# Two edits to a two-layer transformer kernel on one core: expert bias tables loaded per expert, and an added matmul in the first batch's maxima

## Chip, cores and metric

One core of a Trainium2 chip runs the whole program in one launch. The metric is device time in microseconds (us); lower is better. Engines by the profile's names: PE is TensorE, PEld its weight loads, DVE VectorE, ACT ScalarE, POOL GpSimd, SP SyncE, which here only issues transfers.

## What is computed

The input x is 8 sequences of 512 tokens, 256 wide. Two layers, each attention and then a feed-forward part, each with a residual sum and a layer norm behind it:

```
x = LN(x + softmax(q k^T / 4 + alibi) v Wout + b)          # 16 heads of 16
x = LN(x + base + shared low-rank + routed low-rank (top 2 of 6))
x = LN(x + linear attention(elu(q)+1, elu(k)+1) Wproj + b)
h1 = gelu(x rw1[e] + rb1[e]);  out_e = h1 rw2[e] + rb2[e]   # e = 0..7, 512 hidden
x = LN(x + shared expert(x) + sum over the top 2 of p_e out_e)
```

The 4096 tokens are 32 tiles of 128. rb1 is 8 x 512 and rb2 8 x 256 numbers (fp32).

## The kernel before

Every engine runs its own program; they meet at semaphores. There are three phases one behind the other: attention_phase (lines 62 to 676), middle_phase, and expert_phase (lines 1426 to 1995).

**Attention.** Softmax needs for each query the maximum of its scores. It is computed a step ahead of the scores: maxima (line 481) multiplies on PE one query block of 128 with all 512 keys into one of three PSUM banks, ps_ring, and row_max (line 624) reduces the bank on DVE to one column. q, k and v are projected into the same ring (job, line 415). A batch is a row of four groups of heads with eight units each; a unit has two maxima, one block of scores (line 452, into ps_sc, four banks), one exponential on ACT (line 586) and every other time a product of probabilities and v (pv, line 437). The first batch has nothing ahead of it, so its first two groups' maxima, 32 matmuls, are made in a stretch of their own. Its order is the list START:

```python
START = ([(0, 0, "qk", w) for w in range(4)] + [(0, 0, "v", 0)] + [(0, u, "max", e) for u in range(UNITS) for e in range(2)]
         + [(1, u, "max", e) for u in range(2) for e in range(2)] + [(0, 0, "mt", 0)]
         + [(1, u, "max", e) for u in range(2, UNITS) for e in range(2)])
```

PE waits before each item until the bank's last user, three items back, has been emptied (start_bank_is_empty, line 193). "mt" turns the collected maxima around and hands them to SP (mrow_load, line 240). Behind it SP issues the twelve stack loads of the second half (line 231) and, in the first row, the load of the next batch's x into xS (x_load, line 244). ACT waits for it in x_high (line 538), between the third and the fourth exponential of the row (X_SPLIT). The weights whi are four blocks of 128x128 for each half of the width, in fp32r; ps_sc bank 3 is first written by scores in the first row.

**Expert phase.** 104 tiles in pairs: 24 tiles with the shared expert (HEAD), 72 with tokens sorted by routed expert, 8 more with the shared expert. A tile n is transposed on PE (transpose_x, line 1704), copied, multiplied (up, line 1712), gets its bias b1 on DVE (add_b1, line 1885), gelu, is transposed again and multiplied (down, line 1728), and gets b2 on DVE (lines 1897 or 1906). b1 and b2 hold a row for each of the eight routed experts and, in place 8, the shared one, each copied to all 128 partitions. Until tile 24 only place 8 is read; at the head of the round q == R0P (12) DVE waits for the tables (line 1956).

SP issues the loads in program order, all into one queue. loads(p) (line 1592) fetches tiles 2p+2 and 2p+3 into xrow, each when PE has transposed the tile two back; it is called for p = 0 to 3 with two 512 KB loads of x3 (line 1585) behind each of the first three calls, each x3 load only when the one before has landed. Then come the fourth pair of tiles, the last x3 load, the two table loads (lines 1620 and 1621), loads(p) for p = 4 to 10, waits for all scatters, and the loads of the sorted tiles out of slots_scratch. Meanwhile GpSimd scatters the tokens to their slots, 64 indirect transfers (line 1666), and adds the shared bias to the last 8 tiles (line 1669).

Of the kernel before, what the change touches and what calls it, by code (L numbers as in the profile page):

```python
# [27 lines left out]
B, L, D = 8, 512, 256  # L28
H, HD = 16, 16
P = 128  # L30
# [31 lines left out]
def attention_phase(nc, ctx, block_ctx, a, ident, waits_carried, arena, io, o_dram, rec_dram, slots_dram, zero_done):  # L62

    def sb(name, shape, dt):
        return ctx.enter_context(nc.sbuf_tensor(name, shape, dt))
# [8 lines left out]
    whi = sb("wqk_hi", [P, KC, 4, P], F32R)  # L74
# [25 lines left out]
    ps_sc = ctx.enter_context(nc.psum_tensor("ps_sc", [P, 4, L], F32))  # L100
# [76 lines left out]
    def start_bank(q, u, kind, arg):  # L177

        return (START.index((q, u, kind, arg)) - len(START)) % RING
# [13 lines left out]
    def start_bank_is_empty(eng, q, u, kind, arg):  # L193

        n = START.index((q, u, kind, arg))
        if n >= RING:
            eng.wait_ge(*emptied_in_start(START[n - RING]))
# [13 lines left out]
    def side(e):  # L211

        return 64 * e
# [200 lines left out]
    def _(pe):  # L414
# [66 lines left out]
        def maxima(b, q, i, e, bank):  # L481

            if i == 0 and e == 0:
                pe.wait_ge(mstack_in[q // 2], 64 * b + 64)
            jj, qt = i // KT, i % KT
            pe.matmul(ps_ring[:, bank, :], qm[side(e):side(e) + SUB + HD, 2 * q + jj, P * qt:P * qt + P],  # L486
                      km[side(e):side(e) + SUB + HD, 2 * q + jj, :], start=True, stop=True).then_inc(mx_ready, 1)

        for q, u, kind, arg in START:
            start_bank_is_empty(pe, q, u, kind, arg)  # L490
            bank = start_bank(q, u, kind, arg)
            if kind == "max":
                maxima(0, q, u, arg, bank)
            else:
                if kind == "qk" and arg == 0:
                    pe.wait_ge(w_parts, 4)
                if kind == "v":
                    pe.wait_ge(v_in, 48)
                job(kind, arg, arg, bank)
# [264 lines left out]
E1, F1 = 8, 512  # L764
# [647 lines left out]
TT = B * KT  # L1412
# [9 lines left out]
R0P, R1P = HEAD // 2, (HEAD + ROUTED) // 2  # L1422
GROUP = 4


def expert_phase(nc, ctx, block_ctx, a, ident, waits_carried, arena, io, w1, w2, gates_all, picks, x3_dram, slots_dram, y_dram, zero_done, w_in,
                 below, tile_no, sort_in, out):

    def sb(name, shape, dt=F32):
        return ctx.enter_context(nc.sbuf_tensor(name, shape, dt))  # L1430

    def sem(name):
        return ctx.enter_context(nc.semaphore(name))

    b1 = arena[:, :].rearrange("p (e f) -> p e f", e=E1 + 1)
    b2 = sb("b2", [P, E1 + 1, D])
# [49 lines left out]
    tables_in = sem("e_tables_in")  # L1486
# [37 lines left out]
    def routed(n):  # L1524
        return HEAD <= n < HEAD + ROUTED
# [41 lines left out]
    @block.sync  # L1567
    def _(sp):

        def x_load(par, src):  # L1570
            sp.dma_start(xrow[:, par, TAG:], src).then_inc(x_in[par], 16)

        def slot_load(par, src):
            sp.dma_start(xrow[:, par, :], src).then_inc(x_in[par], 16)

        def row_tile(t):
            return x3_dram[bass.ds(t * P, P), :]

        for par in range(2):
            x_load(par, row_tile(par))  # L1580
        sp.dma_start(b1[:, E1:, :], a["sb1"].to_broadcast((P, 1, F1))).then_inc(shared_in, 16)
        sp.dma_start(b2[:, E1:, :], a["sb2"].to_broadcast((P, 1, D))).then_inc(shared_in, 16)
        sp.dma_start(row_no[:, :, :], a["row_no"]).then_inc(shared_in, 16)

        def x3_load(c):

            sp.dma_start(x3[:, bass.ds(GROUP * c, GROUP), TAG:],
                         x3_dram.rearrange("(i p) d -> p i d", p=P)[:, bass.ds(GROUP * c, GROUP), :]).then_inc(x3_in, 16)

        x3_load(0)  # L1590

        def loads(p, from_routed, to_routed, base):

            for par in range(2):
                n = 2 * p + 2 + par
                if from_routed:
                    sp.wait_ge(dest_done, n - 2 - HEAD + 1)
                    sp.sem_inc(waits_carried, 1)
                sp.wait_ge(x_full, 2 * p + par + 1)
                if to_routed:  # L1600
                    slot_load(par, slots_dram[bass.ds((n - HEAD) * P, P), :])
                else:
                    x_load(par, x3_dram[bass.ds((n - base) * P, P), :])

        def result_store(g):
            sp.wait_ge(result_done, g + 1)
            sp.dma_start(out[g].rearrange("t p d -> p t d"), got[g][:, :, 0, :]).then_inc(result_out, 16)

        def head_loads(p):
            loads(p, False, False, 0)  # L1610
            for c in range(2):
                sp.wait_ge(x3_in, 16 * (2 * p + c + 1))
                x3_load(2 * p + c + 1)

        with sp.Fori(0, TT // GROUP // 2 - 1) as p:
            head_loads(p)
        loads(TT // GROUP // 2 - 1, False, False, 0)
        sp.wait_ge(x3_in, 16 * (TT // GROUP - 1))
        x3_load(TT // GROUP - 1)
        sp.dma_start(b1[:, 0:E1, :], a["rb1"].to_broadcast((P, E1, F1))).then_inc(tables_in, 16)  # L1620
        sp.dma_start(b2[:, 0:E1, :], a["rb2"].to_broadcast((P, E1, D))).then_inc(tables_in, 16)
        with sp.Fori(TT // GROUP // 2, R0P - 1) as p:
            loads(p, False, False, 0)
        for h in range(2):
            sp.wait_ge(moved[h], 16 * (TT // 2))
        sp.wait_ge(scattered, 16 * TT)
        loads(R0P - 1, False, True, 0)
        loads(R0P, True, True, 0)
        with sp.Fori(R0P + 1, R1P - 1) as p:
            loads(p, True, True, 0)  # L1630
        loads(R1P - 1, True, False, ROUTED)
        loads(R1P, False, False, ROUTED)
        loads(R1P + 1, False, False, ROUTED)
        for p in range(R1P + 2, PAIRS - 1):
            loads(p, False, False, ROUTED)
        for g in range(TT // GROUP):
            result_store(g)
        sp.wait_ge(result_out, 16 * (TT // GROUP))
# [181 lines left out]
    def _(dve):  # L1820
# [64 lines left out]
        def add_b1(n, par, e):  # L1885
            dve.wait_ge(up_full, n + 1)
            if not (isinstance(n, int) and n == 0):
                dve.wait_ge(gelu_done, n)
            dve.tensor_tensor(pre[:, :].rearrange("p (o f) -> p o f", o=1), ps_up[:, par:par + 1, :], b1[:, e, :],  # L1889
                              ALU.add).then_inc(up_free, 1)  # L1890
# [26 lines left out]
        def destination(n, par, p):  # L1917
            dve.wait_ge(x_in[par], 16 * (p + 1))
            dve.sem_inc(waits_carried, 1)
            dve.tensor_copy(share[:, bass.ds(n - HEAD, 1)], xrow[:, par, 1:2])  # L1920
            dve.tensor_copy(dest[:, bass.ds(n - HEAD, 1)], xrow[:, par, 0:1]).then_inc(dest_done, 1)  # L1921
# [30 lines left out]
        def body(p, q, of_tile):  # L1952
            if 1 <= q < R0P:
                dve.wait_ge(x3_in, 8 * p + 8)
            if q == R0P:
                dve.wait_ge(tables_in, 32)
                dve.wait_ge(x3_in, 16 * (TT // GROUP))
            if q == R1P + 1:
                dve.wait_ge(acc_ready, 1)
                dve.wait_ge(y_free, HEAD)  # L1960
            for par in range(2):
                n, nq = 2 * p + par, 2 * q + par
                if routed(nq):
                    destination(n, par, p)
                if nq < TILES:
                    add_b1(n, par, bass.ds(of_tile[2 + par], 1))
                if nq >= 2:
                    if routed(nq - 2):
                        finish_routed(n - 2, par, bass.ds(of_tile[par], 1), nq - 2 < HEAD + 2)
                    elif nq - 2 < HEAD:  # L1970
                        finish_shared(n - 2, par, n - 2)
                    else:
                        finish_last_shared(n - 2, par, n - 2 - ROUTED)
                if R1P + 1 < q < PAIRS:
                    g = 2 * (p - (R1P + 2)) + par
                    if g and par == 0:
                        shifts(g // 2 - 1)
                    mix_group(g)
                    group_statistics(g)
            if q == PAIRS:  # L1980
                dve.wait_ge(y_free, TILES)
                for g in range(2 * (PAIRS - (R1P + 2)), TT // GROUP):
                    mix_group(g)
                    if g % 2 == 0:
                        shifts(g // 2 - 1)
                    group_statistics(g)
                shifts(TT // GROUP // 2 - 1)
            if q == 1:
                expert_table(last)
# [79 lines left out]
```

## Time and profile before

| | us |
|---|---|
| median of 3 runs | 1307.12 (1305.77 to 1308.45) |
| the profiled execution, its own time | 1299.67 |
| its span in the trace | 1298.0 |
| PE busy | 1155.9 (89%) |
| DVE busy | 795.8 (61%) |
| ACT busy | 573.7 (44%) |
| POOL busy | 488.6 (38%) |

The profile is of one execution. Attention lies at 0 to about 480 us of the span, the middle phase up to 814, the expert phase behind it. Each row of a timeline gives start and duration in us, engine, line, operation, output and inputs, how many instructions were merged, and in square brackets the idle time before it and what ended that. PEclk is the granted clock of PE as a share of 2.4 GHz. SPq are transfers that SP issues; their time to landing stands in the view of the transfers.

### The profile page before, as it was taken

What the parts mean: (1) busy time and instruction counts of PE and PEld (TensorE: products, weight loads), DVE (VectorE), ACT (ScalarE), POOL (GpSimd) and SP (SyncE); (2) the same over time, 40 slices, a digit from 0 to 9 for tenths busy, and PEclk for the clock granted to TensorE, in tenths of its full rate; (3) what the DMA queues carried; (4) which work ended last, traced back from release to release, by engine and by line L of the source; (5) the groups of instructions that cost most, each with busy time, mean ns of one, the idle gap of its engine ahead of it and who ended that gap; (6) DMA issues with size and microseconds to landing.
All of it is one profiled execution on the core that took longest, in us unless ns stands there. A gap on an engine that the chain in (4) does not pass through costs nothing. (4 is left out here: it accounts for less than half of the span.)

```text
span 1298.0 us, 24101 instructions
## 1 busy us (share of the span) xinstructions
PE 1155.9 (89%) x6708; PEld 789.1 (61%) x6709; DVE 795.8 (61%) x1995; ACT 573.7 (44%) x897; POOL 488.6 (38%) x463
## 2 busy tenths in 40 slices
PE   4989999999999984799999996769999999999991
PEld 3555555555555543688888875446666666666661
DVE  5777877787777832688888874623444444444466
ACT  3267666666667671233222222213333333333346
POOL 5054545445454354333333110477122222222265
PEclk8599999999999996899999998889999999999996
DMA  9765777969779663432222011573112222222274
GB/s 176 98 110 119 148 143 128 142 129 135 134 124 164 120 166 118 150 88 90 80 86 74 26 51 61 179 268 130 37 54 65 65 65 65 65 65 64 68 255 161
DMA packets 82909, 144.89 MB, mean 112 GB/s; under 512 B 13280, under 2 KB 44128, under 8 KB 82416
## 3 DMA queue, kind: packets, MB, share of 16 engines
q1 hardware_dynamic: 68656, 97.99, 36.8%
q0 software_dynamic: 14208, 46.36, 10.7%
q8 instruction: 22, 0.36, 0.1%
q14 instruction: 23, 0.19, 0.1%
HBM read 66.04 MB, written 44.44 MB: 85 GB/s over the span
## 5 line engine op out<-in xcount | busy, mean ns | idle before, releaser
L630 DVE TENSOR_REDUCE mx<-ps_ring 128x1 f32<-128x512 f32 x512 | 325.5, 685 | 75.6 <-PE ps_ring L486 70.6
L586 ACT ACTIVATE probs<-ps_sc 128x1024 f32<-128x1024 f32 x256 | 255.5, 1025 | 137.9 <-PE ps_sc L464 92.7
L486 PE MATMUL ps_ring<-km,qm 48*128 48x512 f32 x512 | 203.7, 475 | 15.1 <-DVE mx L630 7.2
L1733 PE MATMUL ps_y<-expert_w,hT 128*128 (+1 forms) x832 | 198.7, 382 | 3.7 <-ACT hT L1792 3.7
L1717 PE MATMUL ps_up<-expert_w,xT 128*128 (+1 forms) x416 | 198.4, 600 | 4.0 <-ACT xT L1780 4.0
L379 POOL TENSOR_TENSOR probs<-probs,near_exp 128x512 f32<-128x512 f32 x96 | 122.9, 1281 | 147.9 <-ACT probs L586 147.9
L464 PE MATMUL ps_sc<-qs,ks 64*128 64x256 f32 x1024 | 169.1, 307 | 8.6 <-DMA qs<-mneg 4.9
L486 PEld LDWEIGHTS ps_ring<-km,qm 48*128 48x128 f32 x512 | 98.1, 193 | 128.8 <-DVE mx L630 77.3
L1674 POOL DMA_INDIRECT routed_scratch<-yrow,dest x72 | 69.1, 959 | 258.8 <-DVE dest L1921 196.3
L1733 PEld LDWEIGHTS ps_y<-expert_w,hT 128*128 128x128 f32 x832 | 151.2, 192 | 21.1 <-ACT hT L1792 4.2
L1792 ACT COPY hT<-ps_h 128x512 f32<-128x512 f32 x104 | 60.9, 586 | 181.9 <-PE ps_h L1725 181.9
L448 PE MATMUL ps_o<-probs,v 128*32 128x512 f32 x1024 | 138.1, 611 | 1.6 <-POOL probs L379 1.5
L464 PEld LDWEIGHTS ps_sc<-qs,ks 64*128 64x128 f32 x1024 | 117.5, 190 | 20.5 <-ACT probs L586 12.8
L1889 DVE TENSOR_TENSOR pre<-ps_up,arena 128x512 f32<-128x512 f32 x104 | 71.9, 692 | 80.8 <-PE ps_up L1717 74.5
L1717 PEld LDWEIGHTS ps_up<-expert_w,xT 128*128 128x128 f32 x416 | 71.8, 193 | 55.5 <-issue 50.6
L1897 DVE TENSOR_TENSOR plus_b<-ps_y,b 128x256 f32<-128x256 f32 x72 | 30.6, 425 | 89.9 <-PE ps_y L1733 89.9
L1780 ACT COPY xT<-ps_x 128x256 f32<-128x256 f32 x104 | 38.7, 372 | 105.5 <-PE ps_x L1709 105.5
L1666 POOL DMA_INDIRECT slots_scratch<-x_all,slot x64 | 62.0, 969 | 24.3 <-issue 17.7
L1709 PEld LDWEIGHTS ps_x<-ident,xrow 128*128 128x128 f32 x208 | 29.6, 144 | 68.2 <-issue 53.3
L1786 ACT ACTIVATE hid<-pre 128x512 f32<-128x512 f32 x104 | 65.8, 633 | 4.1 <-DVE pre L1889 4.1
L1725 PE MATMUL ps_h<-ident,hid 128*128 128x128 f32 x416 | 62.9, 274 | 2.0 <-ACT hid L1786 2.0
L1725 PEld LDWEIGHTS ps_h<-ident,hid 128*128 128x128 f32 x416 | 52.4, 142 | 12.8 <-ACT hid L1786 2.2
(237 smaller groups left out, 1705.3 us busy)
## 6 DMA issues: line engine op xcount, KB each, us to landing
slots_scratch<-blank POOLq DMA_DIRECT2D x24, 387.0 KB, 4.3
xrow<-slots_scratch SPq DMA_DIRECT2D x72, 129.0 KB, 2.1
qs<-qkhi SPq DMA_DIRECT2D x64, 128.0 KB, 5.5
ks<-qkhi SPq DMA_DIRECT2D x64, 128.0 KB, 6.3
o_scratch<-oT SPq DMA_DIRECT2D x32, 256.0 KB, 3.4
expert_w<-in_rw_dram POOLq DMA_DIRECT2D x16, 512.0 KB, 4.8
xS<-in_xT_dram SPq DMA_DIRECT2D x8, 512.0 KB, 3.2
xT<-in_xT_dram SPq DMA_DIRECT2D x8, 512.0 KB, 4.1
```

The lines of the kernel that those rows point to most:

```text
L379: pool.tensor_tensor(block, block, near_exp[:, q - 1, kt // 2, :, :], ALU.mult).then_inc(bent, 1)
L448: m = pe.matmul(ps_o[VW * j:VW * j + VW, :].rearrange("p (f c) -> p f c", f=2), v[:, kt, QUAD * q + j, :], probs[:, kt, :, HALF * j:HALF * ...
L464: m = pe.matmul(bank[e][:, jj, :], ks[side(e):side(e) + 64, 2 * q + jj, P * kt:P * kt + P], qs[side(e):side(e) + 64, 2 * q + jj, HALF * f: ...
L486: pe.matmul(ps_ring[:, bank, :], qm[side(e):side(e) + SUB + HD, 2 * q + jj, P * qt:P * qt + P], km[side(e):side(e) + SUB + HD, 2 * q + jj, ...
L586: act.activation(probs[:, kt, f, :], ps_sc[:, 2 * f:2 * f + 2, :].rearrange("p a b -> p (a b)"), ACT.Exp).then_inc(exp_done, 1)
L630: dve.tensor_reduce(mx[:, q % 2, c:c + 1], ps_ring[:, bank, :], AX.X, ALU.max, negate=True).then_inc(mx_done, 1)
L1674: pool.indirect_dma_start(y_dram, bass.IndirectOffsetOnAxis(ap=dest[:, n:n + 1], axis=0), yrow[:, n % 2, :], None).then_inc(y_out[n % 2], 16)
L1717: m = pe.matmul(ps_up[:, par, :], xT[:, k, :], w1[:, e, k, :], start=k == 0, stop=k == KC - 1)
L1725: m = pe.transpose(ps_h[:, par, P * c:P * c + P], hid[:, P * c:P * c + P], ident[:, :])
L1733: m = pe.matmul(ps_y[:, par, 0:D], hT[:, c, :], w2[:, e, c, :], start=c == 0, stop=c == FC - 1)
L1786: act.activation(hid[:, :], pre[:, :], ACT.Gelu).then_inc(gelu_done, 1)
L1889: dve.tensor_tensor(pre[:, :].rearrange("p (o f) -> p o f", o=1), ps_up[:, par:par + 1, :], b1[:, e, :], ALU.add).then_inc(up_free, 1)
```

## The change

Behind each of the 32 maxima of START, PE now also multiplies the first weight block with the four blocks of the same half (128 columns of weights, 512 moving columns), into ps_sc bank 3, where scores later writes anew. Nothing reads the result and no semaphore is raised. In the expert phase the tables are loaded in eight pieces of 256 KB (b1) and 128 KB (b2): piece e is issued behind loads(4 + e) for e = 0 to 6, and piece 7 right behind piece 6. DVE waits at tile 24 for all sixteen transfers.

```diff
             if kind == "max":
                 maxima(0, q, u, arg, bank)
+                pe.matmul(ps_sc[:, 3, :], whi[:, 0, 0, :], whi[:, 0, :, :], start=True, stop=True)
...
         x3_load(TT // GROUP - 1)
-        sp.dma_start(b1[:, 0:E1, :], a["rb1"].to_broadcast((P, E1, F1))).then_inc(tables_in, 16)
-        sp.dma_start(b2[:, 0:E1, :], a["rb2"].to_broadcast((P, E1, D))).then_inc(tables_in, 16)
-        with sp.Fori(TT // GROUP // 2, R0P - 1) as p:
+        def table_load(e):
+            sp.dma_start(b1[:, bass.ds(e, 1), :], a["rb1"][:, bass.ds(e, 1), :].to_broadcast((P, 1, F1))).then_inc(tables_in, 16)
+            sp.dma_start(b2[:, bass.ds(e, 1), :], a["rb2"][:, bass.ds(e, 1), :].to_broadcast((P, 1, D))).then_inc(tables_in, 16)
+
+        first = TT // GROUP // 2
+        assert R0P - 1 - first == E1 - 1
+        with sp.Fori(first, R0P - 1) as p:
             loads(p, False, False, 0)
+            table_load(p - first)
+        table_load(E1 - 1)
...
             if q == R0P:
-                dve.wait_ge(tables_in, 32)
+                dve.wait_ge(tables_in, 32 * E1)
```

## Rows read from the trace of the kernel before

**Rows 1.** The page's slices, 40 of 32.45 us each: granted clock in tenths.

```profile
PEclk8599999999999996899999998889999999999996
```

**Rows 2.** Chain of waits that ended last, in order of time: start, duration, what.

```profile
855.93 15.13 DMA xrow<-x_scratch
...
1239.28 2.96 DMA routed_scratch<-yrow,dest
```

**Rows 3.** Timeline of SP's queue, 850 to 856 us.

```profile
854.10 0.40 SPq L1587 DMA_DIRECT2D x_all<-x_scratch  x1
854.55 0.53 SPq L1620 DMA_DIRECT2D arena<-in_rb_dram  x1
855.12 0.43 SPq L1621 DMA_DIRECT2D b<-in_rb_dram  x1
```

**Rows 4.** Timeline of PE, 854 to 884 us (the up matmul of tile 9 among the transposes).

```profile
854.47 0.44 PE L1709 MATMUL ps_x<-ident,xrow 128*128 128x128 f32 x2 [2.59 <-DMA xrow<-x_scratch]
...
858.63 0.38 PE L1709 MATMUL ps_x<-ident,xrow 128*128 128x128 f32 x2
...
861.01 1.88 PE L1717 MATMUL ps_up<-expert_w,xT 128*128 128x512 f32 x4
871.10 0.69 PE L1709 MATMUL ps_x<-ident,xrow 128*128 128x128 f32 x2 [8.21 <-DMA xrow<-x_scratch]
...
878.18 0.38 PE L1709 MATMUL ps_x<-ident,xrow 128*128 128x128 f32 x2
...
882.28 0.38 PE L1709 MATMUL ps_x<-ident,xrow 128*128 128x128 f32 x2
```

**Rows 5.** Windows of 5 us: length, busy us of each engine, clock, DMA share, GB/s.

```profile
865.00:870.00 5.00, 0.00 (x0) 0.00 (x0) 0.00 (x0) 0.00 (x0) 3.99 (x6) 0.68 0.97 380
870.00:875.00 5.00, 3.90 (x11) 3.08 (x12) 0.00 (x0) 0.37 (x1) 3.82 (x4) 0.50 0.42 148
```

**Rows 6.** Transfers: count, size of each, median us from issue to landing.

```profile
xrow<-x_scratch SPq DMA_DIRECT2D x32, 128.0 KB, 2.3
x_all<-x_scratch SPq DMA_DIRECT2D x8, 512.0 KB, 4.8
...
slots_scratch<-x_all,slot POOLq DMA_INDIRECT x64, 2.9
...
arena<-in_sb_dram SPq DMA_DIRECT2D x1, 256.0 KB, 3.0
...
b<-in_sb_dram SPq DMA_DIRECT2D x1, 128.0 KB, 3.6
```

**Rows 7.** Timelines of GpSimd, SP's queue and DVE, 905 to 937 us.

```profile
907.23 0.96 POOL L1666 DMA_INDIRECT slots_scratch<-x_all,slot  x1 [0.30 <-issue]
...
923.80 4.37 SPq L1574 DMA_DIRECT2D xrow<-slots_scratch  x2
...
934.35 0.42 DVE L1908 TENSOR_TENSOR acc<-x_all,yrow 128x256 f32 x1 [0.26 <-DVE yrow L1906]
```

**Rows 8.** Timelines of PE and DVE in the first batch's start.

```profile
11.93 1.06 PE L425 MATMUL ps_ring<-xlo,wqk_hi 128*128 128x512 f32 x2
...
15.43 0.63 PE L425 MATMUL ps_ring<-xlo,wqk_hi 128*128 128x512 f32 x2
...
40.01 7.89 DVE L630 TENSOR_REDUCE mx<-ps_ring 128x1 f32<-128x512 f32 x13
```

**Rows 9.** A window of 5 us among the maxima of the start.

```profile
30.00:35.00 5.00, 4.80 (x9) 2.17 (x9) 5.00 (x10) 0.00 (x0) 0.00 (x0) 0.56 1.10 124
```

**Rows 10.** Timeline of PE and ACT in the first row, 55 to 66 us.

```profile
55.88 0.79 PE L486 MATMUL ps_ring<-km,qm 48*128 48x512 f32 x1
56.22 1.14 ACT L542 CAST xhi<-xS 128x512 fp32r<-128x512 f32 x2 [3.86 <-DMA xS<-in_xT_dram]
...
58.33 0.79 PE L464 MATMUL ps_sc<-qs,ks 64*128 64x256 f32 x4 [1.66 <-ACT probs L586]
...
64.98 1.03 ACT L586 ACTIVATE probs<-ps_sc 128x1024 f32<-128x1024 f32 x1 [3.08 <-PE ps_sc L476]
```

## The prediction

> **What bounds the kernel now.** I read the page's slices first, then the chain of waits, then the timelines of the stretches that the two edits touch. The slices [rows 1] show TensorE's clock at its upper level (2.4 GHz, granted 1.00) nearly everywhere; the second slice, 32 to 65 us, is at half (1.2 GHz), and slice 27 dips. These two are where the edits lie. The chain [rows 2] is TensorE from one tile to the next through the expert phase, up to the last scatter at 1239 us, with one long foreign piece: 15.13 us from 855.93 us on in which the chain is a load of a token tile (xrow from the scratch of tokens). That load was issued right behind the two table loads, 2 MB and 1 MB, on the same queue [rows 3].
>
> What the load costs is read from the transposes of x, one pair per tile [rows 4]. A tile in its stride takes 4.10 us (878.18 to 882.28). Between the transposes of tiles 9 and 10 it is 12.47 us (858.63 to 871.10), of which TensorE stood still 8.21 by the row, released by the xrow load. The next tile takes 7.08 us: TensorE's last work ended at 861.01 + 1.88 = 862.89, the granted clock averages 0.68 over 865 to 870 us and 0.50 over 870 to 875 [rows 5], so tile 10 is worked at 1.2 GHz.
>
> **Part 1: the tables one expert at a time.** Removed: two issues in front of tile 10's load. Added: sixteen issues, 256 KB and 128 KB for each expert, seven pairs of them behind loads(p) for p = 4 to 10 and the eighth right behind the seventh. Nothing else moves on SP's queue; the loads of tiles 10 to 23 stay in their order.
>
> - The stall. Without the 3 MB in front, tile 10's load has only the last x3 load ahead of it (512 KB, issued 854.10 us, median 4.8 us to landing) [rows 3, 6]. It is issued at about 855.0, after tile 8's transpose, and lands at about 854.1 + 5.5 = 859.6 (an estimate: 4.8 for the x3 load and something for 128 KB more). Tile 10's transpose wants it at 858.63 + 4.10 = 862.73. So 12.47 becomes 4.10: 8.37 us gained. Without the idle time the clock has no reason to fall, so 7.08 becomes 4.10: 2.98 us gained. Sum 11.35 us.
> - The cost of the pieces. A piece of exactly this form is in the trace: the shared expert's rows, 256 KB in 3.0 us and 128 KB in 3.6 us from issue to landing [rows 6]. A piece goes out after the transpose of tile 2p+1, some 3.7 us ahead of the load of tile 2p+4; that load (2.3 us median) is wanted 8.2 - 0.4 = 7.8 us after its issue. The pieces may thus take 3.7 + 7.8 - 2.3 = 9.2 us before they delay a tile, and take about 4 (3.6 and the 0.4 between the issues). The SP issues themselves (0.43 to 0.53 us each [rows 3], say 1.1 us for a pair) lie in SP's waits. I cost them at 0; from below nothing is gained by them, as no one waits for less than the last, and from above a pair would take 6.6 us if its halves had to follow one another (3.0 + 3.6), still under 9.2.
> - What is late next. Two things can be. GpSimd's scatters do not move with the 11.35 us. The last of them goes out at 907.23 us and lands 2.9 us later (median) [rows 6, 7], so SP's wait for all scatters ends at about 910.1. The first load from the slots was issued at 923.80, on tile 22's transpose, and would now be at 912.4: 2.3 us of slack, and 7.8 - 2.3 = 5.5 more in the tile. The second is VectorE's wait for the tables, which asks now for the last pieces; it stands at the head of tile 24's round, behind the accumulation at 934.35 + 0.42 [rows 7], now 923.4. The last two pairs are issued from about 908.3 to 910.5 and need some 4 to 6 us: in by 916.5, 7 us early.
>
> **Part 2: the extra matmul.** 32 matmuls of 128x128 weights with 512 columns, and as many weight loads, one behind each maximum of the first batch. Nobody waits for them and they wait for nobody; what they cost is TensorE's time in front of the next maximum.
>
> - In the stretch of the maxima, 27 to 47 us, VectorE sets the pace: thirteen reductions in 7.89 us, 0.61 us each, back to back [rows 8]. What a 128x128 matmul with 512 columns takes is read from two such pairs in the rows, 1.06 us at 1.2 GHz and 0.63 at 2.4: the 0.43 between them is one matmul's streaming at the lower clock, or two at the upper. Two per reduction are 0.43 us at the upper clock, under 0.61: cost 0. At the lower clock they are 0.86: 0.25 us lost each, 8.0 us for 32. The clock was still up when this stretch began and was lost in it (0.56 on average from 30 to 35 us [rows 9], so it fell at about 30.6), between maxima with pauses behind each; with the pauses half filled I expect it to stay up. I take 0, with 0 and +8.0 as the bounds (a gain is excluded, as VectorE never waits here).
> - What the upper clock buys behind it. The stretch of the maxima buys nothing, being VectorE's. The first row, from 46.5 us on, now runs at 1.2 GHz. But ScalarE stands in it from 52.35 to 56.22 us for the load of the next batch's x [rows 10], which comes down SP's queue behind twelve stack loads and does not hear of TensorE's clock. TensorE works until 55.88 + 0.79 = 56.67 and then waits for the exponential behind that load until 58.33. At the upper clock VectorE's ring holds it: the start's last reduction ends at 40.01 + 7.89 = 47.90 us [rows 8], and the last maximum before the gap needs a bank that comes free seven reductions and a small copy later, 47.9 + 7 x 0.61 + 0.3 = 52.5. With the product of probabilities and v in front and its own matmul TensorE is done at about 53.5 us (an estimate), and then idles 4.8 us. An idle time of that length costs the clock: behind 862.89 us it was gone within 5 us (0.68 over 865 to 870 means that it fell near 866.8, 3.9 us after the last matmul) [rows 4, 5]. So from 58.33 us TensorE works at 1.2 GHz as before, and nothing has been gained: 0.
> - The nearest bound on the other side: if the clock stays up through that gap, the exponential at 64.98 [rows 10] comes earlier. From 58.33 to 64.98 TensorE is busy nearly throughout, so at twice the clock at most 3.3 us; ScalarE's three exponentials of 1.0 us and the pairs' order leave me at 2.7.
>
> The Trainium skill speaks for more. Its page "TensorE: Matmul & The Clock Gate", section "What's actually happening", says that the throttled clock is the default and that activity releases it; by that alone the extra work would leave the first row at the upper clock and the sum would be 14.05 us, which is rival 1. The trace agrees with the rule in that the clock was lost among the sparse maxima, and it was also lost in a gap; I let the gap decide.
>
> **Sum.** 11.35 + 0 + 0 = 11.35 us. Against the profiled execution: span 1298.0 to 1286.6, own time 1299.67 to 1288.3. The median of the three runs, 1307.12, is 7.45 us above the profiled one; I take the difference over unchanged: 1307.1 - 11.35 = 1295.8 us.
>
> **Rivals.**
> 1. The clock survives the gap and the first row is faster too. For it: tile 9 was worked at its usual 4.1 us (854.47 to 858.63) right behind a gap of 2.59 us [rows 4], so a gap need not cost the clock. Against it: 4.8 us is longer than the 3.9 us after which it fell. 1307.1 - 11.35 - 2.7 = 1293.1 us.
> 2. A part of the stall stays. Tile 10's load is behind the last x3 load, and tile 8's, in the same place, came 2.59 us late [rows 4]. Against it: that one was issued late, as SP itself waited for an x3 load; this one is issued 7.7 us ahead of its need. If 2.6 us stay, 1307.1 - 8.7 = 1298.4 us.
> 3. The extra matmuls bind TensorE. If the clock is down when the maxima begin or falls in spite of them and stays there, 8.0 us are lost: 1303.8 us. Against it: TensorE would then have no pause at all, and such runs brought the clock up between 11.93 and 15.43 us, and again between 871.10 and 878.18 [rows 4, 8], within 7 us; then some eight to fourteen of the maxima pay, 2 to 3.5 us.
> 4. The slower side: the pieces are slow enough to delay every pair of tiles. The mechanism is the same as now, a token load behind table bytes on one queue, seven times. It begins where a pair of pieces takes more than 9.2 us and makes the kernel slower than before where seven such delays pass 11.35 us, 1.6 us each: at 10.8 us a piece. At 12 us it would be 7 x 2.8 = 19.6 us lost: 1315.4 us. The row for a piece says 3.0 and 3.6 us, so this needs three times that.
>
> **Chances.** Forecast 0.72, rival 1 0.10, rival 2 0.08, rival 3 in full or in part 0.07, rival 4 0.03. The range has the forecast with the runs' own spread of 1.4 us on either side and a microsecond for the carried-over difference, and reaches to rivals 1 and 2: 1291.5 to 1300.0. A measurement of this kernel can tell about 0.2% (2.6 us) from no change. Faster by more than that: forecast, rivals 1 and 2 and most of 3, 0.94; within it 0.03; slower 0.03, rival 4.
>
> **What would show it.** Right, if the transposes of tiles 9, 10 and 11 stand 4.1 us apart with the clock at 1.00 across them, the chain has no xrow piece over 6 us, each piece lands in under 5 us, VectorE has no wait at tile 24, and the reductions of the maxima still take 0.60 us with the clock at 1.00 up to about 53 us, then an idle TensorE and 0.50 again before 65. Wrong, if the maxima's reductions are 0.8 us apart (rival 3), if the exponential that stood at 64.98 comes 2 us or more earlier (rival 1), or if tiles 10 to 24 show waits for xrow (rivals 2 and 4).

## The result, and the profile after

The change makes the kernel slower: the interval of the ratio lies above 1. The forecast was 1295.8 us, in a range from 1291.5 to 1300.0.

| | before | after |
|---|---|---|
| median of the runs on the chip | 1305.93 us (6 runs) | 1317.89 us (6 runs) |
| ratio | | 1.0084, 95% interval 1.0055 to 1.0113 |
| profiled execution: span, own time | 1298.0, 1299.67 us | 1313.8, 1315.41 us |
| mean granted clock over the span | 0.952 | 0.944 |

Lines move down with the added code: the extra matmul is L494, the reduction L631, the exponential L587, the transpose of x L1716, the two issues of a piece of the tables L1622 and L1623.

**The page's slices**, 40 of 32.85 us each, granted clock in tenths; they answer to [rows 1]:

```profile
PEclk8579999999999997899999998699999999999996
```

The second slice is at half as before, and now the third is low too: the half clock lasts until about 85 us. Of the three 8s in slices 25 to 27, two are left as an 8 and a 6 (788 to 854 us, ahead of the table loads in either kernel); slice 27, 854 to 887 us, is at 9, and so are the two behind it, in which the pieces go out (from 886 us on).

**The expert phase did what part 1 said.** Timeline of PE and SP's queue, 880 to 896 us; it answers to [rows 3, 4]:

```profile
880.93 0.44 PE L1716 MATMUL ps_x<-ident,xrow 128*128 128x128 f32 x2 [1.25 <-DMA xrow<-x_scratch]
...
885.09 0.38 PE L1716 MATMUL ps_x<-ident,xrow 128*128 128x128 f32 x2
...
889.19 0.38 PE L1716 MATMUL ps_x<-ident,xrow 128*128 128x128 f32 x2
...
893.30 0.38 PE L1716 MATMUL ps_x<-ident,xrow 128*128 128x128 f32 x2
```

```profile
886.21 0.35 SPq L1622 DMA_DIRECT2D arena<-in_rb_dram  x1
886.75 0.35 SPq L1623 DMA_DIRECT2D b<-in_rb_dram  x1
...
894.40 0.35 SPq L1622 DMA_DIRECT2D arena<-in_rb_dram  x1
894.95 0.35 SPq L1623 DMA_DIRECT2D b<-in_rb_dram  x1
```

These are tiles 8 to 11, 4.10 us apart, where tile 10 came 12.47 us behind tile 9 before. A pair of pieces goes out every 8.2 us, two tiles. The transfers, with size of each and median from issue to landing, answer to [rows 6]:

```profile
arena<-in_rb_dram SPq DMA_DIRECT2D x8, 256.0 KB, 3.8
...
slots_scratch<-x_all,slot POOLq DMA_INDIRECT x64, 4.4
b<-in_rb_dram SPq DMA_DIRECT2D x8, 128.0 KB, 4.0
```

The pieces land in 3.8 and 4.0 us at the median, the slowest in 5.3, well under the 9.2 us that they had. GpSimd's scatters grew from a median of 2.9 to 4.4 us, inside their slack. TensorE waits for no token load from 882 us on; tiles 6 and 8, ahead of the pieces, still wait 2.00 and 1.25 us for theirs. From the first load of the expert phase to the end of the span it is 1298.0 - 814.78 = 483.2 us before and 1313.8 - 841.81 = 472.0 after: 11.2 us gained, 11.35 forecast.

**The start lost more than that.** Windows of the start: length, busy us of PE, PEld, DVE, ACT and POOL, clock, DMA share, GB/s; the first three answer to [rows 9]:

```profile
30.00:33.00 3.00, 2.67 (x9) 1.37 (x8) 2.05 (x3) 0.00 (x0) 0.00 (x0) 0.94 1.08 126
33.00:38.00 5.00, 5.00 (x9) 2.08 (x8) 2.80 (x5) 0.00 (x0) 0.00 (x0) 0.58 1.11 130
38.00:50.00 12.00, 12.00 (x18) 4.67 (x17) 5.53 (x8) 0.00 (x0) 0.00 (x0) 0.50 0.47 58
50.00:77.00 27.00, 27.00 (x50) 11.51 (x51) 13.39 (x20) 0.00 (x0) 0.00 (x0) 0.50 0.56 79
77.00:85.00 8.00, 8.00 (x45) 4.98 (x44) 5.87 (x11) 5.88 (x7) 2.50 (x2) 0.50 0.01 2
85.00:90.00 5.00, 5.00 (x51) 3.55 (x48) 3.96 (x6) 2.96 (x3) 0.00 (x0) 1.00 0.00 0
```

TensorE has no idle time by the records, VectorE is busy under half of the time from 38 us on (it was busy all of it in [rows 9]), and the clock falls at about 34 us in spite of a full TensorE. PE, then its weight loads, then VectorE, in the same stretch, against [rows 8]:

```profile
30.97 0.47 PE L486 MATMUL ps_ring<-km,qm 48*128 48x512 f32 x1 [0.33 <-DMA km<-qkhi]
31.37 0.50 PE L494 MATMUL ps_sc<-wqk_hi 128*128 128x512 f32 x1
31.81 0.49 PE L486 MATMUL ps_ring<-km,qm 48*128 48x512 f32 x1
...
34.72 0.79 PE L486 MATMUL ps_ring<-km,qm 48*128 48x512 f32 x1
35.44 0.79 PE L494 MATMUL ps_sc<-wqk_hi 128*128 128x512 f32 x1
36.16 0.79 PE L486 MATMUL ps_ring<-km,qm 48*128 48x512 f32 x1
```

```profile
34.72 0.28 PEld L486 LDWEIGHTS ps_ring<-km,qm 48*128 48x128 f32 x1 [0.44 <-issue]
35.44 0.29 PEld L494 LDWEIGHTS ps_sc<-wqk_hi 128*128 128x128 f32 x1 [0.44 <-issue]
36.16 0.28 PEld L486 LDWEIGHTS ps_ring<-km,qm 48*128 48x128 f32 x1 [0.44 <-issue]
```

```profile
35.55 0.69 DVE L631 TENSOR_REDUCE mx<-ps_ring 128x1 f32<-128x512 f32 x1 [0.75 <-PE ps_ring L486]
36.99 0.69 DVE L631 TENSOR_REDUCE mx<-ps_ring 128x1 f32<-128x512 f32 x1 [0.75 <-PE ps_ring L486]
```

Read the starts, not the durations. A matmul starts 0.72 us behind the one before at half clock, and 0.42 at full; a maximum with its extra is 1.45 or 0.85 us, and either is more than VectorE's 0.61. The record of a weight load starts at the same moment as its matmul's, in both directions: no load has begun while the matmul before it was still streaming. The 0.72 is thus 0.43 of streaming and 0.29 of a load; the experiments below test that reading. VectorE waits 0.75 us ahead of each reduction.

The balance in the two traces, in us: the first maximum starts 3.8 later (30.97 for 27.18, from a load of ident that landed late, on which the v job waits; this load lands differently in every run and isn't the change's); from it to the first scores it is 44.5 for 19.3, +25.2; from there to the copy of the next batch's x 5.8 for 9.75, -4.0, as ScalarE no longer waits for that x [rows 10]; to the expert phase +2.0; the expert phase -11.2. Sum +15.8, the difference of the spans.

### The profile page after: what moved, and what is told of

Read it like the earlier page. It is cut to its first block and busy times, and to the rows that moved or that the text cites. A ratio compares the mean times of both kernels' runs of the same rounds, so it can differ in the third digit from the quotient of the medians.

```text
span 1313.8 us, 24207 instructions
## 1 busy us (share of the span) xinstructions
PE 1180.5 (90%) x6740; PEld 798.2 (61%) x6741; DVE 799.7 (61%) x1995; ACT 572.8 (44%) x897; POOL 489.6 (37%) x463
## 5 line engine op out<-in xcount | busy, mean ns | idle before, releaser
L631 DVE TENSOR_REDUCE mx<-ps_ring 128x1 f32<-128x512 f32 x512 | 328.0, 685 | 92.7 <-PE ps_ring L486 88.2
L587 ACT ACTIVATE probs<-ps_sc 128x1024 f32<-128x1024 f32 x256 | 255.2, 1024 | 163.1 <-PE ps_sc L464 92.5
L486 PE MATMUL ps_ring<-km,qm 48*128 48x512 f32 x512 | 209.4, 475 | 15.2 <-DVE mx L631 7.0
L486 PEld LDWEIGHTS ps_ring<-km,qm 48*128 48x128 f32 x512 | 98.5, 192 | 132.5 <-DVE mx L631 70.2
L1716 PEld LDWEIGHTS ps_x<-ident,xrow 128*128 128x128 f32 x208 | 29.4, 143 | 59.4 <-issue 53.0
```

Of the source, the lines that this page charges most:

```text
L587: act.activation(probs[:, kt, f, :], ps_sc[:, 2 * f:2 * f + 2, :].rearrange("p a b -> p (a b)"), ACT.Exp).then_inc(exp_done, 1)
L631: dve.tensor_reduce(mx[:, q % 2, c:c + 1], ps_ring[:, bank, :], AX.X, ALU.max, negate=True).then_inc(mx_done, 1)
```

## The experiments

Theory A: where a matmul on 128 rows of the array and one on 48 follow each other, the weight load of the second stands in the open. Rivals: B, a wait or a signal, of the maximum or of the extra work, holds the load back; R, the 128-row matmul is slow by itself here. Each kernel is the changed one but for the edit shown.

**1. One edit alone, each way.** First the extra matmul taken out:

```diff
-                pe.matmul(ps_sc[:, 3, :], whi[:, 0, 0, :], whi[:, 0, :, :], start=True, stop=True)
```

> The change without its extra matmuls. My theory: the two edits are independent, and the tables are worth what was forecast, 11.2 us (the changed kernel's expert phase was 472.0 us from its first load against 483.2 before): span about 1286.8 us, ratio to the kernel before 0.991. Rival: the pieces gain only because the late start gave other transfers room, then under 8 us, ratio over 0.994. TensorE's tiles 9 to 11 stand 4.1 us apart under mine.

Measured 1294.89 us, ratio 0.9903 (0.987 to 0.9936) to the kernel before; timed again beside later kernels:

> The same kernel as e1_tables_only (the pieces of the tables, no extra matmul), timed once more beside the next two for their comparison: 1293 to 1296 us.

1293.14 us, 0.9912 (0.9894 to 0.993). On a median of 1307 that is 11.5 to 12.7 us gained. Part 1 stands as forecast. From the first load of the expert phase to the end it is 474.9 us in the first of the two traces and 471.8 in the second, for 472.0 with both edits. No run here loads the tables late but whole, so whether the cutting or the later place gains is not separated. Then the kernel before with nothing but the extra matmul:

> The kernel before with only the extra matmul. My theory: all of the loss is in the stretch of the first batch's maxima, whose 32 pairs take 1.45 us each at 1.2 GHz in place of 0.61: about 27 us, less what the load of x in the first row had cost (about 3): span about 1322 to 1325 us, ratio 1.018 to 1.021. Rival: some of the loss came with the tables' pieces; then the ratio is under 1.014.

1323.61 us, ratio 1.0151 (1.0109 to 1.0192), some 20 us lost. That is a little under the 1.018 to 1.021 expected; the interval reaches into that range and below the rival's 1.014 as well, so the ratio alone does not part them, and the trace does: 44.4 us from the first maximum to the first scores, as with both edits. Its VectorE has the same wait:

```profile
35.50 0.69 DVE L631 TENSOR_REDUCE mx<-ps_ring 128x1 f32<-128x512 f32 x1 [0.76 <-PE ps_ring L486]
36.95 0.69 DVE L631 TENSOR_REDUCE mx<-ps_ring 128x1 f32<-128x512 f32 x1 [0.76 <-PE ps_ring L486]
```

The two parts add up to 1.0054 with the first measurement of the tables alone and 1.0063 with the second; the change measured 1.0084 (1.0055 to 1.0113). Within these intervals no interaction shows: the loss is the extra matmul's.

**2. The same number of extra matmuls, on part of the rows.** On the maximum's own 48 rows:

```diff
-                pe.matmul(ps_sc[:, 3, :], whi[:, 0, 0, :], whi[:, 0, :, :], start=True, stop=True)
+                h = arg
+                rows = slice(side(h), side(h) + SUB + HD)
+                pe.matmul(ps_sc[:, 2 + h, :], whi[rows, 0, 0, :], whi[rows, 0, :, :], start=True, stop=True)
```

> Tables in pieces, and the extra matmul on the same 48 rows of the array as the maximum in front of it (weights with weights cut to these rows, results in ps_sc bank 2 or 3 by side), so that both have the same shape of stationary operand. Theory A, a weight load stands open wherever the array changes between 128 rows and a part of them: here there is no such change, two matmuls cost 0.43 us or a little more at 2.4 GHz, VectorE's reductions stay 0.61 us apart and the stretch of the maxima ends within 20 us of its start; span 1284 to 1290 us. Theory B, the maximum's own wait or signal keeps the weight load from going ahead: 0.86 us a pair at 2.4 GHz and 1.45 at 1.2 as in the changed kernel, span about 1313 us.

1295.09 us (one run), span 1293.5. PE at half clock, and its weight loads:

```profile
33.99 0.62 PE L496 MATMUL ps_sc<-wqk_hi 48*128 48x512 f32 x1
33.99 0.79 PE L486 MATMUL ps_ring<-km,qm 48*128 48x512 f32 x1
34.59 0.62 PE L496 MATMUL ps_sc<-wqk_hi 48*128 48x512 f32 x1
34.59 0.79 PE L486 MATMUL ps_ring<-km,qm 48*128 48x512 f32 x1
```

```profile
33.99 0.28 PEld L486 LDWEIGHTS ps_ring<-km,qm 48*128 48x128 f32 x1
34.16 0.33 PEld L496 LDWEIGHTS ps_sc<-wqk_hi 48*128 48x128 f32 x1
34.59 0.29 PEld L486 LDWEIGHTS ps_ring<-km,qm 48*128 48x128 f32 x1
```

L496's load at 34.16 is 0.43 us ahead of its matmul at 34.59, under other work. The pair is 0.60 us, VectorE's own pace, and nothing is lost; the span is 3.5 us above the 1284 to 1290 expected, but no slower than the kernel with the tables alone (1290.3 and 1295.9 in its two traces). L486's own load starts with its matmul here too, as it waits for VectorE to empty its bank; so that sign means an open load only where no wait holds the matmul back. On the other 48 rows (`h = 1 - arg`):

> As the one before, but the extra matmul takes the other half of the rows (64 to 111 for a maximum on 0 to 47, and the other way round). Theory A: no change of the array's shape either, and the two can stream side by side, so a pair costs 0.43 us or less at either clock; reductions 0.61 us apart; span 1284 to 1290 us. Theory B: 0.86 to 1.45 us a pair, span about 1313 us. If A holds, the clock in the stretch tells whether such work keeps it at 2.4 GHz.

1299.16 us (one run), span 1297.6; the two matmuls start together and the reductions are 0.60 us apart, with the span again above the 1284 to 1290 expected, by 7.6 us. And on the 64 rows of the maximum's half, timed (`slice(side(h), side(h) + 64)`):

> The extra matmul works on the 64 rows of the maximum's own half of the array (banks by half), so the array is never asked for 128 rows in this stretch, while more rows work than with 48. Theory A: no open load, a pair takes under 0.61 us even at half clock, reductions every 0.60 us without idle time ahead, and the time is that of the pieces of the tables alone, 1294 to 1297 us. Rival S (it is the different number of rows, 48 against anything else, that leaves the load open, or the different width of the weights' row): pairs of 1.4 us at half clock and a time of 1312 to 1320 us.

1296.79 us, ratio 0.9918 (0.988 to 0.9956): that of the tables alone. The clock was at half in most of that stretch (0.53 on average from 35 to 50 us) and the pace stayed 0.60. Rival S is out, and B falls for the extra work, since as many instructions on the same queue and in the same place cost nothing (for the maximum's own wait see 6). R is not answered by these three: their extras run beside a maximum on the other half of the array (both start at 33.99 above), which one on 128 rows can't. The next four keep the 128 rows.

**3. Two extras behind each maximum.** The added line stands twice.

> Two of the extra matmuls behind each maximum instead of one. Theory A (the weight load stands in the open only where the array goes from 128 rows to 48 or back; between two matmuls of the same 128 rows it is loaded under the one before): from an extra to the next extra 0.43 us at half clock, as in the q/k job, and the two changes stay 0.725 us each, so 1.88 us a maximum, the stretch of 44.5 us from the first maximum to the first scores grows by some 12 to 14 us to about 57, and the span comes to about 1326. Rival R (each 128-row matmul costs 0.725 us at half clock here, whatever stands before it, as its operands or its bank are slow): 2.18 us a maximum, stretch about 67 us, span about 1336. Rival C (a longer run of full-array work keeps the clock up): granted clock above 0.9 in 38 to 50, 1.07 us a maximum, span under 1315.

1334.95 us (one run), span 1333.4. PE, then the weight loads:

```profile
39.27 0.79 PE L486 MATMUL ps_ring<-km,qm 48*128 48x512 f32 x1
39.99 0.79 PE L494 MATMUL ps_sc<-wqk_hi 128*128 128x512 f32 x1
40.58 0.63 PE L495 MATMUL ps_sc<-wqk_hi 128*128 128x512 f32 x1
41.14 0.79 PE L486 MATMUL ps_ring<-km,qm 48*128 48x512 f32 x1
```

```profile
39.99 0.29 PEld L494 LDWEIGHTS ps_sc<-wqk_hi 128*128 128x128 f32 x1 [0.44 <-issue]
40.15 0.33 PEld L495 LDWEIGHTS ps_sc<-wqk_hi 128*128 128x128 f32 x1
41.14 0.28 PEld L486 LDWEIGHTS ps_ring<-km,qm 48*128 48x128 f32 x1 [0.65 <-DVE mx L632]
```

The second extra's load runs at 40.15, under the first extra; the loads of L494 and L486 start with their matmuls. A maximum with two extras takes 41.14 - 39.27 = 1.87 us, A's 1.88 and not R's 2.18: the second adds 0.43, bare streaming. The starts are 0.72, 0.59 and 0.56 apart, as part of an open load lies behind the start of its matmul's record (0.79 us long with an open load, 0.63 without); together they are 3 x 0.43 and two loads of 0.29. From the first maximum to the first scores it is 60.1 us, against A's 57 and R's 67, as all 32 groups ran at half clock here. Rival C is out for the same reason: the granted clock was 0.50. The span is 7 us over A's figure and only 3 under R's, so by the span alone R would be the nearer; the step and the stretch decide. Three of the 7 us are in the stretch, and the rest is not traced.

**4. A quarter of the columns.** `ps_sc[:, 3, 0:P]` and `whi[:, 0, 0, :]` as the moving operand.

> The extra matmul moves 128 columns instead of 512; it still loads 128 x 128 weights. Theory A (streaming and an open load add up: 0.725 = 0.43 + 0.29 at half clock): the step from extra to maximum shrinks by three quarters of 0.43, to about 0.40 us, the pair from 1.45 to about 1.13 us at half clock, which is still above the 0.60 us of VectorE's reduction; stretch about 35 us against 44.5, span about 1304 to 1306. Rival R (the cost is a fixed time for a change of the tile, which streaming hides in part): the pair stays above 1.3 us and the span above 1310. If the load were hidden, the pair would be 0.60 us, as VectorE gives it, and the span 1293 to 1298.

1304.25 us (one run), span 1302.7.

```profile
39.84 0.79 PE L486 MATMUL ps_ring<-km,qm 48*128 48x512 f32 x1
40.56 0.47 PE L494 MATMUL ps_sc<-wqk_hi 128*128 128x128 f32 x1
40.96 0.79 PE L486 MATMUL ps_ring<-km,qm 48*128 48x512 f32 x1
```

The pair is 1.12 us, A's 1.13 and under R's 1.3. Streaming of 512 and 128 columns at half clock is 0.43 + 0.11; the other 0.58 is two loads of 0.29, neither covered.

**5. The same 32 matmuls, unmixed.**

```diff
-                pe.matmul(ps_sc[:, 3, :], whi[:, 0, 0, :], whi[:, 0, :, :], start=True, stop=True)
...
+        for _ in range(32):
+            pe.matmul(ps_sc[:, 3, :], whi[:, 0, 0, :], whi[:, 0, :, :], start=True, stop=True)
         pe.wait_ge(near_done, 2)
```

> All 32 extra matmuls in one block behind the last maximum of the first batch and ahead of the first scores, 128 rows after 128 rows. Theory A: no open loads; the maxima run every 0.60 us as VectorE reads them, the block lasts 32 x 0.43 = 13.8 us if the clock stays at half and 32 x 0.22 = 7.0 us at full; some 3 to 5 us of it come back where the stall for the x load in the first row goes. Span 1296 + 9 = 1299 to 1306, about 10 to 15 us under the interleaved form with the same matmuls. Rival R (each 128-row matmul costs 0.725 us here): block 23 us, span 1313 or more. On the clock: where the block takes the granted clock back to 1.00 and the first row then runs at full clock, the span comes under 1299.

1293.12 us (one run), span 1291.5. Timeline of PE, then windows:

```profile
48.20 9.42 PE L501 MATMUL ps_sc<-wqk_hi 128*128 128x512 f32 x32
```

```profile
40.00:50.00 10.00, 9.91 (x19) 5.09 (x19) 9.11 (x16) 0.00 (x0) 0.00 (x0) 0.50 0.81 108
50.00:55.00 5.00, 5.00 (x19) 3.95 (x18) 0.00 (x0) 0.00 (x0) 0.00 (x0) 0.78 1.11 123
55.00:60.00 5.00, 4.86 (x35) 3.70 (x35) 1.85 (x4) 1.26 (x2) 0.00 (x0) 1.00 0.64 129
```

The span is under the 1299 to 1306 expected. All 32 take 9.4 us, 0.29 each on average, the clock rises inside the block, and the first row begins at full. R is out: it has 23 us for the block. Timed with the kernel without extras, and with a block of 16 (`range(16)`):

> The same kernel as e9_block_behind (all 32 extra matmuls in one block), timed beside the kernel without them. Theory A with the clock: the block takes some 9.4 us, of which 4.8 us lie where ScalarE waited for the x load of the next batch and the rest comes back as the first row runs at full clock, so its time is that of the tables alone within 3 us, 1291 to 1297 us, and in any case 15 us under the interleaved form. If the one look of before was luck and the block costs what it lasts beyond the wait, 4 to 5 us: 1298 to 1300.

> Half the block, 16 matmuls behind the last maximum. If it is the block that takes the clock back to full while the x load is waited for anyway, half of it still does and ends some 2 to 4 us sooner, but the x load's arrival then sets the next step: within 1 us of the full block, 1291 to 1296. If the clock is still at half when the first scores begin, it is as the tables alone, 1294 to 1296, plus none of the 7 us that the block lasts at half, since the wait for x takes it in.

1298.93 us, ratio 0.9947 (0.9929 to 0.9965), and 1299.2 us, 0.994 (0.9919 to 0.996), where the tables alone, timed beside them, had 0.9912. The hope for 1291 to 1297 missed (the other case, 1298 to 1300, is what came), and so did the one that half a block would be cheaper or free (1291 to 1296). A block costs 0.3% to 0.4% by the ratios, some 4 us (6 by the medians), of the tables-only kernel, though the intervals just overlap. So the single 1293.12 had been a low draw. What the first row gains at full clock doesn't pay for the block. Where those 4 us lie stays open: in the profiled executions the block is only 1.8 us longer from the first maximum to the end of the span (1293.3 - 30.55 = 1262.7 against 1290.3 - 29.44 = 1260.9): 9.2 us more up to the first scores and 7.9 less from there to the expert phase. But 18 to 19 us under the interleaved form, with the same matmuls, stands.

**6. Fewer changes.** The extras four by four behind every fourth maximum, `for _ in range(4 if (u, arg) in ((1, 1), (3, 1), (5, 1), (7, 1)) else 0)`.

> The same 32 extra matmuls of 128 rows, four behind every fourth maximum instead of one behind each: 16 changes between 48 and 128 rows in place of 64. Theory A (each change costs an open load, 0.725 - 0.43 = 0.30 us at half clock; without a change a step is 0.43): four maxima and four extras take 6 x 0.43 + 2 x 0.725 = 4.03 us of TensorE, the stretch to the first scores 30 to 34 us against 44.5, span 1299 to 1304. Rival R (the cost is the extra matmul's own): 4 x 1.45 = 5.8 us for the eight, stretch 44 us and span 1312 to 1316, as in the changed kernel.

1311.55 us (one run), span 1309.9. PE at half clock, then the weight loads of its first row:

```profile
39.12 1.22 PE L486 MATMUL ps_ring<-km,qm 48*128 48x512 f32 x3
40.70 0.79 PE L486 MATMUL ps_ring<-km,qm 48*128 48x512 f32 x1 [0.36 <-DVE mx L632]
41.42 2.07 PE L495 MATMUL ps_sc<-wqk_hi 128*128 128x512 f32 x4
43.42 1.22 PE L486 MATMUL ps_ring<-km,qm 48*128 48x512 f32 x3
```

```profile
39.12 0.50 PEld L486 LDWEIGHTS ps_ring<-km,qm 48*128 48x128 f32 x3 [0.65 <-issue]
```

Eight matmuls take 43.42 - 39.12 = 4.30 us; A said 4.03, R 5.8. The four extras take 2.00 = 0.72 + 3 x 0.43. My 4.03 had the inside wrong: three maxima on alternating halves overlap and take less than 0.43 each, but the fourth waits 0.36 us for one of the three banks, which VectorE has yet to empty. The loads settle the rest of B. All three are over at 39.62, and the third maximum starts only at 39.12 + 1.22 - 0.63 = 39.71: its load ran ahead, under a maximum of its own half, although it has the same wait for a bank as the first, whose load behind the extras stands open. The stretch from the first maximum (34.82) to the first scores (69.44) is 34.6 us against 44.5, at the edge of A's 30 to 34. The span is 6 us above A's range: this run's v job began at 31.14 us against 27.01 in the changed kernel, 4.1 of it; 2 us are unexplained.

## Why the prediction was wrong

- **Part 1, the stall and the clock there: right.** 11.35 forecast, 11.2 in the trace, 11.5 to 12.7 by the kernel with this part alone. Stride 4.10, clock 1.00, no late token load from tile 9 on: rivals 2 and 4 didn't happen. The landing was put at 3.0 to 3.6 us and was 3.8 and 4.0, and the slowest took 5.3 where all were to land in under 5.
- **Part 2, the size of a pair: the step that failed.** "Two per reduction are 0.43 us at the upper clock, under 0.61: cost 0. At the lower clock they are 0.86". Measured 0.85 and 1.45. The 0.43 came from the q/k job [rows 8], where 128 rows follow 128 rows and each load hides. It was taken over to a stream that alternates 48 and 128 rows, where neither load hides (experiments 3 and 4). With the right sizes even the upper clock loses 0.85 - 0.61 = 0.24 us a pair, 7.7 for 32, and the lower 1.45 - 0.61 = 0.84, 26.9; the trace has +25.2, some pairs having run at full clock. The upper bound of +8.0 was a third of it: it had the 0.25 us a pair that streaming costs at half clock, and left out the two loads, 0.59.
- **The price stood in the trace of the kernel before.** There the v job's sixteen matmuls of 128 rows run into a maximum on 48 rows, at full clock; PE, then the load:

```profile
75.70 2.05 PE L430 MATMUL ps_ring<-wv,xT 128*128 128x128 f32 x16
77.68 0.50 PE L486 MATMUL ps_ring<-km,qm 48*128 48x512 f32 x1
```

```profile
77.68 0.18 PEld L486 LDWEIGHTS ps_ring<-km,qm 48*128 48x128 f32 x1
```

The sixteen start 0.12 us apart on average, the last at 75.70 + 2.05 - 0.28 = 77.47, and the maximum 0.21 behind it, its load starting with it. Experiment 4 has the same step as 0.40 at half clock.

- **The clock in the stretch: also wrong.** "with the pauses half filled I expect it to stay up". The windows have TensorE busy in full, and the clock fell at about 34 us and stayed at half until 85. Why it falls there is open; with it up, the same pairs would have cost 7.7 us. It also fell in the kernels whose extras on 48 and 64 rows cost nothing. Where the load is hidden, as in experiment 2, that fall costs nothing.
- **Rival 3** had the right engine and sign and the wrong size: 8.0 us, and a chance of 0.07. Its counter-argument, that a TensorE without a pause brings its clock up, was borrowed from streams of 128-row matmuls. The only slower case held the pieces of the table, not this.
- **The first row.** The forecast kept ScalarE's wait for the next batch's x and so gained nothing. In the changed kernel the row starts so late that the x is there: 4.0 us came back, which no part of the forecast had. In the kernels with the block the first row starts at the upper clock, and what that gained was less than the block cost.
- **The sum**: +25.2 less 4.0 for part 2 in the trace, about +20 us by the kernel with it alone, where the forecast had 0; part 1's -12 leaves the slower kernel.

The Trainium skill's page "TensorE: Matmul & The Clock Gate", section "Step-by-step: what each phase is for", says that weight loads are pulled ahead of running matmuls where the row groups don't conflict or the load goes to the background buffer. The runs agree for 128 rows behind 128 (the load at 40.15 for the matmul at 40.58) and for 48 behind 48 of the same half (34.16 for 34.59). Between 48 and 128 rows the rows show no load ahead of its matmul, so for this pair of shapes the measurement decides.

## What to carry over

Take a matmul's price from rows in which the matmul before it has the same rows of the array: ask of each added one what stands before and behind it, as the price of a change of shape falls on its neighbour too. The quick test is the distance between starts, and, where no wait holds the matmul back, whether a load's record starts with its matmul's or ahead of it. Keep full-array work together instead of strewing it among small tiles, and load a big table in pieces behind the loads that are due sooner: no kernel here is shown to be faster than the tables in pieces with no extra matmul, 0.991 of the kernel before.

## What the runs showed of the chip that I had not expected

- A change between 48 and 128 rows leaves a weight load of 0.29 us (half clock) or about 0.2 us (full) uncovered, each way: steps of 0.72 and 0.42 us where 128 rows behind 128 rows take 0.43 and 0.22.
- Matmuls on 48 or 64 rows of different halves of the array start together (33.99 and 33.99), so an extra one on part of the rows was free even at half clock.
- TensorE's clock was at half over 50 us of gapless records in the changed kernel, strewn with 128-row matmuls, and in all of 30 to 100 us in the one with two of them behind each maximum. The block of 32, with its loads hidden, brought it to full within itself. What of the stream the clock follows is not settled here.
